# A two-layer decoder with two expert mixtures: GpSimd's weight splits, the order of the loads and the merged orders

## The edit

The loads: the context, the first weights behind the head, the mask and the third part of the attention weights are now all issued by SyncE, and only after the head (x, constants, columns) has landed; ScalarE issues the first part of the attention weights alone. The mixture weights come in the order 0, 1, 2, 3 (both up loads of mixture 0, then its down loads), with the last part of the attention weights after these four. GpSimd's string has all splits of mixture 1 before the last steps of the tiles. The strings of the other engines and the counts of matmuls on zeros are new too.

```diff
--- before.py
+++ after.py
@@ -99,27 +99,27 @@
 N_HEAD = H_COLS + N_COLS
 
 
-CLOCK = {"start": (10, 0), "x0T": (1, 1), "m0.pT1": (1, 0), "m0.oT": (0, 1), "v1.0": (3, 0), "o1.0": (2, 0),
-        "m1.pT1": (1, 0), "m1.q": (0, 2), "m2.q": (1, 1), "m2.xT": (0, 1), "m2.oT": (2, 2), "m2.s0": (0, 13),
-        "m2.pT1": (0, 1), "x6T": (2, 0), "m2.o0": (0, 1), "m2.w0": (0, 9)}
+CLOCK = {"start": (10, 0), "x0T": (1, 1), "m0.s0": (0, 4), "x2T": (1, 0), "zT": (2, 0), "m1.pT1": (1, 0),
+        "m1.q": (0, 2), "m2.q": (1, 1), "m2.xT": (0, 1), "m2.oT": (2, 2), "m2.s0": (0, 14), "m2.pT1": (0, 1),
+        "x6T": (2, 0), "m2.o0": (0, 1), "m2.w0": (0, 7)}
 
 TABLES = ("gelu_and_others", "natural_log_exp_and_others", "silu_and_others", "gelu_and_others", "silu_and_others", )
 WEAVE = {
     "tensor":
-        "00011c0d10d10000d001111dc1100000d0000c0111110111111000000000000011111101110001100111111000001100"
-        "00000111110000000111uu1111uu11uu1111100uuvvvvuu0vvuuvv0v0000000000011uuvv001uu1v011010111vvvv000"
-        "001100111000011111000000000000011111000011001110000010000111111110111111111000000110000000111110"
-        "111110000000111111111111100000000010uu0uu11111110uuuu01uu11111111uuvv11vvuuvvvvuuvvvv11vvvv01101"
-        "0101001",
+        "0001100010000c10d00111c10d10011110001c00101111010000100000d000d0000d0010110110100101101011100001"
+        "01111001110001000uu11uu111u1u1uu011101u1111u10uuvvvv0000000011uvvvuv0000uu0v1vv1v00111111vvv0000"
+        "v01100011100011100110000000111000011010001100000101011000101111110111010011110101001000000111111"
+        "001101001000011000111111101101100011110uuuu011111uuu10uuu0uu1111111u1uvv1vvuvvvv1vv1vvuv0vv00v11"
+        "0101011",
     "scalar":
-        "010d01d0c1d100cd0111000001111010100100010111hh1hh1hhh0hkkkkkkk0khhhh1hh1hhkkkk00kk0kk00000010100"
-        "1011111010000110t0t1111100thh1t1thh10h1hkkkk1hkhkkk",
+        "010001c1d010c011d100000d10d10101010001011hhh1h011hhh0h11hkkhhkkh1hkkhhkkh1kkkk00kk0kk00000010100"
+        "1011111010000110t0t1111100thh1t1thhh10h1kkkkhk1kkkh",
     "vector":
-        "0c010d1dd010cc11c000d0110111010101001001011rhh1hh100hkhhhkkk00h0k0h0hk01kkh101hhh0h1kk0kk10k1101"
-        "kk001k001101010011111100010010100011110110010101g1ghhggg1g11hh1ggg1ghghjkjgjkjjgjkjkjjjgjgjkjkjj"
-        "gj0101kh1010h1k001100101",
+        "0001c10c01c1dd1c0000110d011d0101001001010h1hhh10hhhh11100k0kh0hh01kkkh0kk0k1h0hh1h01k1kkk0110rkk"
+        "k1k0010011010100111111000100101001011101100101011ghggggh1gh11hg1hgg1ggghgjkgjkjjjkjjkjgjgkj0j0jk"
+        "j0jjhj110k101h01k0101101",
     "gpsimd":
-        "10scsd0sssssss1ss0ssssssssdss1ss1sscss0s10010s1s11ss01",
+        "10csdsssssssssdsss0s0ss1ssssssssssssscs1ss101100011101",
 }
 
 
```

```diff
@@ -276,7 +276,7 @@
         watt_in = [sem(f"watt_in{n}") for n in range(len(W_PARTS) - 1)]
         mask_in, b2_in, stored = sem("mask_in"), sem("b2_in"), sem("stored")
 
-        loads = [0, 2, 1, 3] + list(range(W_GA1 // LOAD, W_MIX // LOAD))
+        loads = [0, 1, 2, 3] + list(range(W_GA1 // LOAD, W_MIX // LOAD))
         parts = (list(range(W_UP0 // PART, W_UP0 // PART + E))
                  + [x for c in range((W_UP1 - W_GA1) // PART) for x in (W_GA1 // PART + c, W_UP1 // PART + c)])
         wmix32_in = [sem(f"wmix32_in{n}") for n in loads]
@@ -370,15 +370,20 @@
         @block.sync
         def _(sp):
             sp.dma_start(head[:], t["head"]).then_inc(head_in, 16)
+            sp.wait_ge(head_in, 16)
             sp.dma_start(cs[:].rearrange("p t d -> p (t d)"), t["ctx"]).then_inc(ctx_in, 16)
-            at = slice(W_PARTS[1], W_PARTS[2])
-            sp.dma_start(watt[:, at], t["watt"][:, at]).then_inc(watt_in[1], 16)
+
+            def weights(n):
+                at = slice(W_PARTS[n], W_PARTS[n + 1])
+                sp.dma_start(watt[:, at], t["watt"][:, at]).then_inc(watt_in[n], 16)
+
+            weights(1)
+            sp.dma_start(kmask8[:], t["mask"]).then_inc(mask_in, 16)
+            weights(2)
             sp.dma_start(b2[:], t["b2"]).then_inc(b2_in, 16)
-            sp.wait_ge(head_in, 16)
             for n in loads:
-                if n == loads[2]:
-                    at = slice(W_PARTS[3], W_PARTS[4])
-                    sp.dma_start(watt[:, at], t["watt"][:, at]).then_inc(watt_in[3], 16)
+                if n == loads[4]:
+                    weights(3)
                 sp.dma_start(wmix32[:, n * LOAD:(n + 1) * LOAD], t["wmix"][:, n * LOAD:(n + 1) * LOAD]).then_inc(wmix32_in[n], 16)
             for i in range(TILES):
                 sp.wait_ge(*dve_did[i].after("l5"))
@@ -865,14 +870,8 @@
                     nc.scalar.preload_act_table_set(name)
                     yield
 
-            def weights(n):
-                at = slice(W_PARTS[n], W_PARTS[n + 1])
-                act.dma_start(watt[:, at], t["watt"][:, at]).then_inc(watt_in[n], 16)
-
-            weights(0)
+            act.dma_start(watt[:, 0:W_PARTS[1]], t["watt"][:, 0:W_PARTS[1]]).then_inc(watt_in[0], 16)
             nc.scalar.preload_act_table_set("natural_log_exp_and_others")
-            act.dma_start(kmask8[:], t["mask"]).then_inc(mask_in, 16)
-            weights(2)
             act.wait_ge(head_in, 16)
             weave({"0": tile(0), "1": tile(1), "h": hidden(0), "k": hidden(1), "c": context(0), "d": context(1), "t": tables()}, WEAVE["scalar"])
 
```

## The computation

```python
x = ln(x + rope_attention(x))                          # one head of 128
x = ln(x + cross_attention(x, ctx, mask))              # 16 heads of 8       (m0)
z = x + attention(x) @ Wo + bo                         # one head
g = softmax(z @ Wg + bg)                               # 8 experts, all used (mixture 0)
x = ln(z + sum_e g[e] * (relu(z @ W1[e] + b1[e]) @ W2[e] + b2[e]))     # inner 512
x = ln(x + attention16(x))                             # 16 heads of 8       (m1)
q = x @ Wq + bq; o = q + attention16(q, ctx)           # 16 heads of 8       (m2)
o = ln(o) * g0 + b0
x = ln(x + (ln(o + gelu(o @ Wo + bo)) * g1 + b1))
r = top2_gates(x @ router.T)                           # mixture 1
x = ln(x + sum_e r[e] * ((silu(x @ Wgate[e].T) * (x @ Wup[e].T)) @ Wdown[e].T))   # inner 256
```

## Baseline

| | |
|---|---|
| median of 3 runs | 125.36 us (125.28 to 125.39) |
| the profiled execution: time, span of its slowest core | 125.75 us, 123.9 us |
| spans of the 8 cores | 120.6 to 123.9 us |
| busy, share of the span: TensorE | 110.3 us, 89% |
| VectorE | 84.6 us, 68% |
| ScalarE | 58.5 us, 47% |
| GpSimd | 43.4 us, 35% |
| matmuls on zeros in bank_a (L406, 37 of them) | 12.0 us |
| splits: 16 casts, 16 subtractions | 9.8 us, 18.5 us |
| DMA | 10.12 MB |

### Its profile

One profiled execution on the slowest core, in us unless ns is written; L12 is line 12 of the kernel. 1 busy time (PEld: TensorE's weight loads), 2 busy tenths in 40 slices (PEclk: granted clock), 3 DMA queues, 4 the chain that ended last, 5 costly groups with the idle time before them and its releaser, 6 DMA issues.

```text
span 123.9 us, 3274 instructions; the slowest of 8 cores (120.6 to 123.9 us)
## 1 busy us (share of the span) xinstructions
PE 110.3 (89%) x1196; PEld 84.0 (68%) x1196; DVE 84.6 (68%) x305; ACT 58.5 (47%) x185; POOL 43.4 (35%) x73
## 2 busy tenths in 40 slices
PE   6769989899999999999999999999989697899940
PEld 2147564487658989999968745674458474899930
DVE  0036775985437645737669748857888979999982
ACT  4012544984555843233428437762885671553000
POOL 7130127001999999500000694011052317000011
PEclk9986999999999999999999999999999999999999
DMA  2998999999910000000000000000000000000001
GB/s 58 214 243 253 323 330 327 336 349 320 370 50 0 8 0 0 5 0 0 5 0 0 3 5 0 0 5 3 0 0 5 0 0 0 5 3 0 5 0 42
DMA packets 2336, 10.12 MB, mean 82 GB/s; under 512 B 392, under 2 KB 784, under 8 KB 1424
## 3 DMA queue, kind: packets, MB, share of 16 engines
q1 hardware_dynamic: 1888, 9.08, 22.8%
q10 hardware_dynamic: 432, 0.83, 2.5%
HBM read 9.78 MB, written 0.13 MB: 80 GB/s over the span
## 4 chain that ended last, share of the span: by engine, by line
PE 60%; DVE 17%; ACT 9%; DMA 5%; issue 4%; POOL 2%; POOLq 1%; DVEq 0%; ACTq 0%
PE bank_c L629 8%; PE bank_x L629 8%; DMA watt<-in_watt 5%; PE bank_a L519 4%; PE bank_c L393 4%; PE bank_b L554 4%; ACT probs L775 3%; PE bank_a L396 3%; PE bank_b L396 3%; PE bank_x L393 2%; PE bank_b L398 2%; PE bank_a L398 2%; PE bank_a L397 2%; PE bank_b L397 2%; ACT L865 2%
## 5 line engine op out<-in xcount | busy, mean ns | idle before, releaser
L1227 POOL TENSOR_TENSOR rstd<-ve,half 128x1 f32<-128x1 f32 x10 | 5.7, 569 | 54.5 <-DVE ve L892 54.5
L1214 POOL TENSOR_TENSOR wup<-wmix,wup 128x512 f16<-128x512 f32 x16 | 18.5, 1157 | 0.6
L406 PE MATMUL bank_a<-idle 128*128 128x512 f16 x37 | 12.0, 438 | 1.5 <-DVE idle L1188 1.2
L629 PE MATMUL bank_c<-wmix,h 128*128 128x128 f32 x96 | 13.3, 278 | 0.0
L629 PE MATMUL bank_x<-wmix,h 128*128 128x128 f32 x96 | 13.1, 277 | 0.0
L396 PE MATMUL bank_a<-x,wup 128*128 128x128 f16 x64 | 11.6, 220 | 1.1 <-DVE x L1172 0.9
L1211 POOL CAST wup<-wmix 128x512 f16<-128x512 f32 x16 | 9.8, 615 | 6.2 <-DMA wmix<-in_wmix 6.2
L629 PEld LDWEIGHTS bank_c<-wmix,h 128*128 128x128 f32 x96 | 11.8, 192 | 0.1
L629 PEld LDWEIGHTS bank_x<-wmix,h 128*128 128x128 f32 x96 | 11.8, 192 | 0.0
L806 ACT ACTIVATE h<-bank_a,head 128x128 f32<-128x128 f32 x32 | 9.6, 367 | 4.2 <-PE bank_x L629 3.0
L396 PE MATMUL bank_b<-x,wup 128*128 128x128 f16 x64 | 11.6, 219 | 0.0
(11 more groups left out here) (217 smaller groups left out, 276.6 us busy)
## 6 DMA issues: line engine op xcount, KB each, us to landing
wmix<-in_wmix SPq DMA_DIRECT2D x7, 1024.0 KB, 19.0
watt<-in_watt SPq DMA_DIRECT2D x1, 900.0 KB, 12.9
watt<-in_watt ACTq DMA_DIRECT2D x1, 520.0 KB, 8.5
head<-in_head SPq DMA_DIRECT2D x1, 286.0 KB, 6.5
watt<-in_watt ACTq DMA_DIRECT2D x1, 256.0 KB, 6.7
watt<-in_watt SPq DMA_DIRECT2D x1, 256.0 KB, 8.0
cs<-in_ctx SPq DMA_DIRECT2D x1, 128.0 KB, 6.5
out<-head SPq DMA_DIRECT2D x2, 64.0 KB, 1.5
```

What stands on the lines that cost most here:

```text
L406: mm(banks[x][i][:], idle[:, 0:P], idle[:], start=True, stop=True)
L629: last = mm(y_slot(i, e), h32[:, i, c % HIDDEN], wmix32[:, at:at + D], start=c % inner == 0, stop=c % inner == inner - 1)
L1214: g.tensor_tensor(wup[:, 1, to], wmix32[:, at], wup[:, 0, to], ALU.subtract).then_inc(*wup_lo.done(n))
```

## Expected

It took the start (waiting for head and first weights) and layer 1's second attention half (VectorE's short chains releasing TensorE) as bounds: 125.4 - 1.7 - 1.2 = 122.5 us, said as 122.8 for losses in new orders, range 120.9 to 125.2.

## Timing with the edit

New time over old: 0.9676, so faster.

| | before | after |
|---|---|---|
| time, median of 4 runs | 125.38 us (125.28 to 125.49) | 121.69 us (120.58 to 124.39) |
| profiled execution: time, span of its slowest core | 125.75, 123.9 us | 122.18, 120.4 us |
| spans of the other cores | 120.6 to 123.6 us | 117.9 to 118.6 us |

The ratio is 0.9676, with a 95% interval of 0.9595 to 0.9757: the kernel is faster, by 3.2%. The mean of the changed kernel is 121.32 us (three runs).

What follows compares the result with a forecast made beforehand.

Steps and rivals of the forecast that it cites:

- the late mechanism: Second attention half of layer 1: a GpSimd split beside VectorE's 128x128 step made it 1.23 us, not 0.35; TensorE idled 0.94.
- The late term of the sum: Second attention half of layer 1: without splits beside VectorE's chains of short operations, 1.2 us of gain.
- the term for the start: Start, where all engines wait for head and first weights: holding other loads back lands both near 5 us, gaining 1.7 us.
- a similar one in the gates: Gates, before the last expert products: a second collision of a split with VectorE, worth about 0.9 us.
- The early splits: Before 50 us: GpSimd's splits fit there, as it stood idle early on and VectorE mostly reads the accumulators; no size given.
- I expect them to be just in time: Context's products, now issued behind tile 0's first scores: the later context would not hold them up; no size given.
- The strongest way to a slower time: First cross-attention: late context, mask and third weights hold it up 2 to 3 us, early splits slow VectorE; then 126.3 us.
- lost orders: Whole kernel: some of the gain may be lost in new orders, so 122.8 us was said instead of 122.5.

## Review

### Why the prediction was right

The changed kernel takes 121.69 us, 3.7 us less than before (medians); 122.8 us was predicted, with a range of 120.9 to 125.2. The direction and the late mechanism held. The late term of the sum was too small, and the term for the start, near in size, was credited to the wrong part of the change.

- **The main cause: GpSimd's splits beside VectorE's short steps.** The prediction read one step of 1.23 us beside a split of 1.15 us, 0.88 us more than its twin without a split, named a similar one in the gates, put each at about 0.9 us, and counted 1.2 us for both. It is 2.0 us. From the start of that step to the end every core took 27.9 us (one 28.2) before, and takes 25.8 to 26.0 now. GpSimd's order put alone into the kernel before (with the two up loads of the first mixture issued first, which it needs) brought the stretch to 25.8 us and the time from 125.1 to 122.8 us; eleven split steps put back into the changed kernel brought 27.7 to 27.8 us again. The three collisions in that stretch cost 0.88 us (1.23 for 0.35), 0.91 us (a gate step of 1.08 us for 0.17) and 0.26 us (a norm of 0.61 for 0.35), together 2.05 us, and all of it arrives at the end: each stands in the chain of work that ended last, from the norms to the last expert products. The step that was mis-sized is "without splits there I count 1.2 us": the discount from 1.8 had no row behind it, and the third collision was missed. The new orders of the other engines and the counts of matmuls on zeros, the rival, gave nothing here.
- **The early splits are nearly free.** The prediction had them fit before 50 us, as GpSimd stood idle early on; before, it was idle for 9.65 us up to 30.6 us, and now the last one starts at 50.41 us. VectorE's total fell by 3.1 us (84.6 to 81.5), so the collisions were removed and not merely moved: early on, VectorE mostly reads the accumulators, and such steps aren't slowed (the subtraction of the maxima took 0.69 us both with and without a split beside it before). The Trainium skill, SBUF — State Buffer, section "Who interferes with whom", says that a VectorE instruction with two SBUF inputs contends with a GpSimd instruction that reads SBUF, and calls it an exclusive lock. The trace agrees: the 1.23 us step and the gate step of 1.08 us, which take both inputs from SBUF, started 0.07 and 0.11 us after a split and ended 0.15 and 0.03 us after its end, and the reads of the accumulators weren't slowed. Other steps on SBUF differ among themselves: the norm of 0.61 us reads one full tile and a scalar for each row and was slowed beside a cast, while an aggregation of statistics (L889), wholly inside a split, took its usual 0.18 us.
- **The start: 1.7 us counted for the earlier head.** The landing moved as forecast: the first use of the weights came 1.9 us earlier from slowest core to slowest core (7.50 to 5.60 us), 1.6 us earlier on core 4 alone (5.87). (A landing near 5 us instead of 7.4, as the prediction's working has it, would give 2.4 us; it counted 1.7.) But the prediction read one core and took it for all. Half of the cores already had their weights at 4.8 to 5.2 us before; the time is that of the slowest core, and a late landing costs its core 1.4 to 2.7 us up to the late stretch (in the kernel before, on cores at nearly full clock). A core with early weights was slow too (95.0 us up to the late stretch, against 92.7 to 92.9 on the other early ones): TensorE waited 0.95 us for a later part of the weights there, and the granted clock was then 0.50 for some microseconds. The held-back loads alone brought nothing (ratio 1.0037, 0.9981 to 1.0093): on the slowest core TensorE then waited 1.33 us for the later context and 1.32 us for GpSimd's spread of the keys behind a later cast. With the spreads issued first, the second wait was gone, and the ratio was still 0.9963 (0.9900 to 1.0026). With the small loads issued at once again in the changed kernel, it took 0.5 us more (121.86 against 121.32 us), which the runs don't separate from zero. Added to GpSimd's order the held-back loads gave 0.7 us (122.8 to 122.0 us), and the other engines' orders on top another 0.7 us (122.0 to 121.3 us), both with two or three runs on a side. So the start's 1.5 us or so is a joint gain of loads and orders, about half each, and this division is not firm.
- **"I expect them to be just in time."** The context's products were just in time in the changed kernel, where TensorE takes the context after tile 0's first scores: no core's TensorE waits for it there. With TensorE's old order it waited 1.3 to 1.5 us on the slowest core in each of the three kernels with held-back loads. The strongest way to a slower time that the prediction named, the late context, is what happened when the loads were held back alone, and together with the wait for the spread it left nothing of the gain of the start.
- The sum of 2.9 us, less 0.3 us for lost orders, was 1.1 us short of the median: 0.8 us of it is the late term; the orders gave something rather than took the 0.3 us.

### What to carry to other kernels

Where GpSimd converts weights while VectorE runs a chain of short steps on SBUF, look in the timeline for steps that take several times as long as the same step elsewhere, and put the conversions where VectorE reads the accumulators; count every such step in the chain in full. A load that is held back for another one can pay nothing while the in-order engines still take the held one's work first; look for the new wait. On several cores, read the landing of the first loads on each: the slowest core, and not the one shown, sets the time.

### What the runs showed of the hardware

The same first loads, the head issued at 0.73 us, were usable at 4.8 to 5.2 us on four cores and at 7.1 to 7.5 us on the other four when 0.9 MB more of small loads was issued right behind them, and at 4.66 to 5.87 us on all eight when it wasn't; which cores are late changes from run to run. A step on only 8 columns beside a split took 1.08 us instead of 0.17: the loss is that of the split's duration, not of the step's size. And waits of 0.95 to 1.5 us in TensorE's first 20 us were followed, on some cores and not on others, by granted clocks of 0.50 to 0.89 for several microseconds (after 0.95 us on core 6 of the kernel before and after 1.02 us on core 0 of the changed one; not after 1.33 us with the loads held back alone, nor after 1.53 us with GpSimd's order added); why only on some stayed open.
